# Expert layer: a router with held weights in 32-column groups, and the two experts chosen by quarters

**Trace summary.** How to read it: one execution, slowest core, us unless ns; L and a number is a source line. 1 busy time by engine, 2 the same in 40 slices (tenths; PEclk the granted TensorE clock), 3 DMA queues, 4 the chain that set the end, 5 groups by cost and what they waited for, 6 DMA issues and landing times. The chain is left out here.

```text
span 8523.7 us, 125863 instructions
## 1 busy us (share of the span) xinstructions
PE 7632.1 (90%) x41908; PEld 5495.3 (64%) x41908; DVE 6548.0 (77%) x7404; ACT 4581.3 (54%) x12756; POOL 6071.8 (71%) x3149
## 2 busy tenths in 40 slices
PE   6999999999996759999999999967999998888798
PEld 3444444444442348888888888835868778788775
DVE  5677676677674769999999999876878638999734
ACT  3445544545542457777777777513656614454404
POOL 1767766767772569999999999803868808999705
PEclk7999999999998769999999999978999989888888
DMA  6222222222212564444444444352000000000000
GB/s 173 45 57 49 52 52 57 52 50 49 49 37 113 211 209 109 103 107 108 108 107 107 104 109 109 99 231 81 25 22 23 33 37 21 1 1 1 22 9 21
DMA packets 517245, 628.66 MB, mean 74 GB/s; under 512 B 284104, under 2 KB 320464, under 8 KB 508816
## 3 DMA queue, kind: packets, MB, share of 16 engines
q1 hardware_dynamic: 516624, 620.94, 26.9%
HBM read 413.32 MB, written 173.81 MB: 69 GB/s over the span
## 5 line engine op out<-in xcount | busy, mean ns | idle before, releaser
L1684 POOL TENSOR_TENSOR m_c_h<-m_h,m_c 128x2048 f32<-128x2048 f32 x520 | 2341.4, 4578 | 44.9 <-DVE m_h L1671 44.8
L1671 DVE TENSOR_TENSOR_SCAN m_h<-m_decay,m_ps_x 128x1024 f32<-128x1024 f32 x1040 | 2272.1, 2263 | 89.8 <-issue 59.2
L1584 PE MATMUL m_ps_y<-m_c_h,m_ident 128*128 128x256 f32 x8320 | 1981.2, 381 | 2.2 <-POOL m_c_h L1684 2.2
L1002 DVE TENSOR_REDUCE l_max_by_cell<-l_ps_all 128x32 f32<-128x512 f32 x2048 | 1321.5, 685 | 725.5 <-PE l_ps_all L792 718.8
L930 ACT ACTIVATE l_probs<-l_ps_all 128x512 f32<-128x512 f32 x2048 | 1077.2, 602 | 1224.1 <-PE l_ps_all L828 1223.3
L1584 PEld LDWEIGHTS m_ps_y<-m_c_h,m_ident 128*128 128x128 f32 x8320 | 1511.6, 190 | 175.1 <-POOL m_c_h L1684 4.5
L987 POOL TENSOR_TENSOR l_probs_added<-l_probs 128x512 f32<-128x512 f32 x704 | 902.9, 1282 | 670.1 <-ACT l_probs L930 666.2
L2698 POOL TENSOR_TENSOR s_late<-s_late,s_products 128x1024 f32<-128x1024 f32 x352 | 857.8, 2478 | 307.7 <-ACT s_products L2680 307.7
L2238 POOL TENSOR_TENSOR l_probs_low<-l_probs,l_probs_high 128x512 fp32r<-128x512 f32 x512 | 663.2, 1305 | 540.4 <-ACT l_probs_high L2221 530.3
L1608 ACT ACTIVATE m_b_diagonals<-m_steps,m_b_rows 128x32 fp32r<-128x32 f32 x4160 | 966.8, 306 | 3.2 <-DMA m_b_rows<-b_t 3.1
L2649 PE MATMUL s_ps_all<-s_m_parts,s_bins_high 128*128 128x256 f32 x4096 | 803.3, 298 | 155.8 <-DVE s_acc L2739 150.3
(11 more groups left out here) (390 smaller groups left out, 11672.6 us busy)
## 6 DMA issues: line engine op xcount, KB each, us to landing
m_delta_u<-du_t SPq DMA_DIRECT2D x1040, 128.0 KB, 3.6
m_c<-c_windows SPq DMA_DIRECT2D x130, 512.0 KB, 4.2
l_queries<-q_parts SPq DMA_DIRECT2D x192, 256.0 KB, 4.7
du_t<-m_delta_u_high SPq DMA_DIRECT2D x128, 256.0 KB, 3.0
du_t<-m_delta_u_low SPq DMA_DIRECT2D x128, 256.0 KB, 3.0
ys<-m_y SPq DMA_DIRECT2D x256, 126.0 KB, 4.8
m_direction<-ys SPq DMA_DIRECT2D x12, 2048.0 KB, 14.3
l_q_parts<-q_parts SPq DMA_DIRECT2D x32, 512.0 KB, 8.4
```

Source lines behind the costliest of these rows:

```text
L1002: dve.tensor_reduce(dst, src, AX.X, ALU.max).then_inc(max_taken, 1)
L1584: ins = pe.matmul(y_ps[:, group % 2, 0:DIRS * SPAN].rearrange("p (d t) -> p d t", d=DIRS), ident[:, :], ch[:, group % CH, :, n, :], start= ...
L1671: dve.tensor_tensor_scan(h[:, u % H, :], decay[:, pair % 2, ct, k % 2, :, :].rearrange("p n t -> p (n t)"), x_ps[:, u % X, :], 0.0, ALU.mu ...
L1684: pool.tensor_tensor(ch[:, group % CH, 2 * pair % DIRS:2 * pair % DIRS + 2, :, :].rearrange("p d n t -> p d (n t)"), h[:, 2 * pair % H:2 * ...
```

**Timings so far.**

| What | Value |
|---|---|
| median of three runs | 8542.6 us |
| the profiled execution: time, span | 8525.73 us, 8523.7 us |
| TensorE / VectorE / ScalarE / GpSimd busy, whole span | 90% / 77% / 54% / 71% |
| the stage `experts`: first logits to the end of the span | 8330.72 to 8523.7 us |
| logits on TensorE | 8330.72 to 8357.79 us |
| from the logits to the first matmul after the turned gates | 8357.82 to 8375.21 us |
| one block of the main loop from 8382 us on | 2.16 us: experts 4 x 0.43, the rest 4 x 0.11 |
| 8400 to 8450 us: TensorE / VectorE / ScalarE / GpSimd busy, granted clock | 50.00 / 27.30 / 30.31 / 42.01 us, 1.00 |

**Reference program.**

```python
def _L3_ffn_ref(x, router_w, router_b, expert_w, expert_b):
    B, N, D, C, E, K = (8, 8192, 128, 128, 8, 2)      # called with B = 2, N = 4096
    router_probs = jax.nn.softmax(x @ router_w + router_b, axis=-1)
    top_p, top_i = jax.lax.top_k(router_probs, K)
    top_p = top_p / jnp.sum(top_p, axis=-1, keepdims=True)
    expert_out = jnp.einsum('bnd,edc->bnec', x, expert_w) + expert_b
    gathered = jnp.take_along_axis(expert_out, top_i[..., None], axis=2)
    return jnp.einsum('bnk,bnkc->bnc', top_p, gathered)
...
t = t + _L3_ffn_ref(_ln_t(t), ...)
```

**Change tried.** The router's weights are padded with zeros to 32 columns and held; the tokens are streamed past them, 512 at a time. Four such matmuls write to four different groups of 32 rows (experts) of one bank, and four quarters of 2,048 tokens are made so. ScalarE and VectorE copy two quarters each to SBUF, and 16 matmuls against columns of the identity pick the eight rows of each group and turn them to token order. Of the chain that chooses the experts, only the bias, the maximum, the subtraction and the exponential still run over all blocks. The rest is cut into nine steps of one or two operations over 16 blocks (128 x 128 values): the first quarter is chosen ahead of the main loop, the others one step a block in blocks 2 to 10 of the quarter ahead of them, with their transpose in block 13 and its copy in block 14. Two copies of the whole probabilities and gates fall away.

```diff
@@ -3031,8 +3031,13 @@
     GROUP = P // E
     ON_VECTOR = 4
     PAIRS = BLK // 2
+    QUARTERS = BLK // GROUP
+    WIDE_E = P // QUARTERS
+    PICK_FROM, PICK_STEPS, TURN_AT, TURNED_AT = 2, 9, 13, 14
     with Mem(nc, stage) as m:
         eb = m.sb("expert_b", [P, GROUP, P])
+        rw_padded = m.sb("router_w_padded", [P, WIDE_E])
+        by_expert = m.sb("logits_by_expert", [P, QUARTERS, TW])
         gates_t = m.sb("gates_turned", [P, BLK // GROUP, P])
         pr = m.sb("probs", [P, BLK, E])
         rest, hit, key, gate = (m.sb(n, [P, BLK, E]) for n in ("rest", "hit", "key", "gate"))
@@ -3046,6 +3051,7 @@
         own = m.sem("own")
         logits, gated, shifted, expd, mixed, turned, turned_ok = (
             m.sem(n) for n in ("logits", "gated", "shifted", "expd", "mixed", "turned", "turned_ok"))
+        padded, routed, even_out, odd_out = m.sem("padded"), m.sem("routed"), m.sem("even_out"), m.sem("odd_out")
         cleared, bias_in = m.sem("cleared"), m.sem("bias_in")
         x_ok, late_ok, early_ok, joined, accd = (m.sem(n) for n in ("x_ok", "late_ok", "early_ok", "joined", "accd"))
         slot_stored = [m.sem(f"slot_stored{i}") for i in range(4)]
@@ -3066,8 +3072,23 @@
 
         @block.tensor
         def _(pe):
-            for t in range(BLK):
-                ins = pe.matmul(lg_ps[:, t * E:(t + 1) * E], xs[:, t * P:(t + 1) * P], rw[:, :], start=True, stop=True)
+            def turn_gates(c):
+                pe.wait_ge(gated, c + 1)
+                pe.transpose(gt_ps[:, c * P:(c + 1) * P], gates[:, c * P:(c + 1) * P], ident[:, :]).then_inc(turned, 1)
+
+            pe.wait_ge(padded, 1)
+            for c in range(QUARTERS):
+                for g in range(QUARTERS):
+                    n = QUARTERS * c + g
+                    o = ex_ps[g * WIDE_E:(g + 1) * WIDE_E, c // 2, c % 2 * TW:(c % 2 + 1) * TW]
+                    ins = pe.matmul(o, rw_padded[:, :], xs[:, n * TW:(n + 1) * TW], start=True, stop=True)
+                ins.then_inc(routed, 1)
+            for c in range(QUARTERS):
+                pe.wait_ge(odd_out if c % 2 else even_out, c // 2 + 1)
+                for q in range(QUARTERS):
+                    o = lg_ps[:, c * P:(c + 1) * P].rearrange("p (g q e) -> p q g e", g=QUARTERS, q=QUARTERS)[:, q, :, :]
+                    pick = ident[:, :].rearrange("p (g e) -> p g e", g=QUARTERS)[:, :, 0:E]
+                    ins = pe.matmul(o, by_expert[:, c, q * P:(q + 1) * P], pick, start=True, stop=True)
             ins.then_inc(logits, 1)
             for t in range(BLK):
                 if t >= 2:
@@ -3077,13 +3098,12 @@
                     o = ex_ps[:, t % 2, half * TW:(half + 1) * TW]
                     pe.matmul(o, xs[:, t * P:(t + 1) * P], ew[:, half * TW:(half + 1) * TW], start=True, stop=True)
                 if t == 0:
-                    pe.wait_ge(gated, 1)
-                    for c in range(BLK // GROUP):
-                        ins = pe.transpose(gt_ps[:, c * P:(c + 1) * P], gates[:, c * P:(c + 1) * P], ident[:, :])
-                    ins.then_inc(turned, 1)
-                    pe.wait_ge(turned_ok, 1)
+                    turn_gates(0)
                     pe.wait_ge(bias_in, 16 * GROUP)
-
+                if t % GROUP == TURN_AT and t // GROUP + 1 < QUARTERS:
+                    turn_gates(t // GROUP + 1)
+                if t % GROUP == 0:
+                    pe.wait_ge(turned_ok, t // GROUP + 1)
                 if t >= 2:
                     pe.wait_ge(x_ok, t - 1)
                 o = xt_ps[:, t % 2, 0:P]
@@ -3092,10 +3112,14 @@
 
         @block.scalar
         def _(act):
+            for c in range(0, QUARTERS, 2):
+                act.wait_ge(routed, c + 1)
+                act.activation(by_expert[:, c, :], ex_ps[:, c // 2, 0:TW], ACT.Copy).then_inc(even_out, 1)
             act.wait_ge(shifted, 1)
             act.activation(pr[:, :, :], rest[:, :, :], ACT.Exp).then_inc(expd, 1)
-            act.wait_ge(gated, 1)
             for t in range(BLK):
+                if t % GROUP == 0:
+                    act.wait_ge(gated, t // GROUP + 1)
                 pair, half = t // 2, t % 2
                 act.wait_ge(mixed, t + 1)
                 if pair >= 2:
@@ -3127,38 +3151,64 @@
         @block.vector
         def _(dve):
             own_chain = Chain(dve, own)
+            own_chain.link(dve.memset(rw_padded[:, :], 0.0))
+            dve.tensor_copy(rw_padded[:, 0:E], rw[:, :]).then_inc(padded, 1)
             dve.memset(eb[:, :, :], 0.0).then_inc(cleared, 1)
+            for c in range(1, QUARTERS, 2):
+                dve.wait_ge(routed, c + 1)
+                dve.tensor_copy(by_expert[:, c, :], ex_ps[:, c // 2, TW:2 * TW]).then_inc(odd_out, 1)
+
+            def wide(a, blocks):
+                return a[:, blocks, :].to_broadcast((P, blocks.stop - blocks.start, E))
+
+            def find_top(c, n, step):
+
+                own_blocks = slice(c * GROUP, (c + 1) * GROUP)
+                top, weights, found = (top1, pr, gate) if n == 0 else (top2, rest, key)
+                h, k = hit[:, own_blocks, :], key[:, own_blocks, :]
+                ranks = rank[:, :].rearrange("p (a e) -> p a e", a=1).to_broadcast((P, GROUP, E))
+                if step == 0:
+                    own_chain.link(dve.tensor_reduce(top[:, own_blocks, :], weights[:, own_blocks, :], AX.X, ALU.max))
+                    own_chain.link(dve.tensor_tensor(h, weights[:, own_blocks, :], wide(top, own_blocks), ALU.is_equal))
+                if step == 1:
+                    own_chain.link(dve.tensor_tensor(k, h, ranks, ALU.mult))
+                    own_chain.link(dve.tensor_reduce(best[:, own_blocks, :], k, AX.X, ALU.max))
+                if step == 2:
+                    own_chain.link(dve.tensor_tensor(h, k, wide(best, own_blocks), ALU.is_equal))
+                    own_chain.link(dve.tensor_tensor(found[:, own_blocks, :], h, wide(top, own_blocks), ALU.mult))
+
+            def take_gates(c, step):
+
+                own_blocks = slice(c * GROUP, (c + 1) * GROUP)
+                if step < 3:
+                    find_top(c, 0, step)
+                if step == 3:
+                    own_chain.link(dve.scalar_tensor_tensor(rest[:, own_blocks, :], hit[:, own_blocks, :], -2.0, pr[:, own_blocks, :], ALU.mult, ALU.add))
+                if 3 <= step < 6:
+                    find_top(c, 1, step - 3)
+                if step == 6:
+                    own_chain.link(dve.tensor_tensor(gate[:, own_blocks, :], gate[:, own_blocks, :], key[:, own_blocks, :], ALU.add))
+                if step == 7:
+                    own_chain.link(dve.tensor_tensor(tot[:, own_blocks, :], top1[:, own_blocks, :], top2[:, own_blocks, :], ALU.add))
+                    own_chain.link(dve.reciprocal(inv[:, own_blocks, :], tot[:, own_blocks, :]))
+                if step == 8:
+                    dve.tensor_tensor(gate[:, own_blocks, :], gate[:, own_blocks, :], wide(inv, own_blocks), ALU.mult).then_inc(gated, 1)
+
+            def copy_gates(c):
+                dve.wait_ge(turned, c + 1)
+                dve.tensor_copy(gates_t[:, c, :], gt_ps[:, c * P:(c + 1) * P]).then_inc(turned_ok, 1)
+
+            everything = slice(0, BLK)
             dve.wait_ge(logits, 1)
-
-            def wide(a):
-                return a[:, :, :].to_broadcast((P, BLK, E))
-
             lg = lg_ps[:, :].rearrange("p (t e) -> p t e", e=E)
             rbw = rb[:, :].rearrange("p (a e) -> p a e", a=1).to_broadcast((P, BLK, E))
-            rkw = rank[:, :].rearrange("p (a e) -> p a e", a=1).to_broadcast((P, BLK, E))
             own_chain.link(dve.tensor_tensor(pr[:, :, :], lg, rbw, ALU.add))
             own_chain.link(dve.tensor_reduce(best[:, :, :], pr[:, :, :], AX.X, ALU.max))
-            dve.tensor_tensor(rest[:, :, :], pr[:, :, :], wide(best), ALU.subtract).then_inc(shifted, 1)
+            dve.tensor_tensor(rest[:, :, :], pr[:, :, :], wide(best, everything), ALU.subtract).then_inc(shifted, 1)
             dve.wait_ge(expd, 1)
-            own_chain.link(dve.tensor_copy(rest[:, :, :], pr[:, :, :]))
-            for n, top in enumerate((top1, top2)):
-
-                own_chain.link(dve.tensor_reduce(top[:, :, :], rest[:, :, :], AX.X, ALU.max))
-                own_chain.link(dve.tensor_tensor(hit[:, :, :], rest[:, :, :], wide(top), ALU.is_equal))
-                own_chain.link(dve.tensor_tensor(key[:, :, :], hit[:, :, :], rkw, ALU.mult))
-                own_chain.link(dve.tensor_reduce(best[:, :, :], key[:, :, :], AX.X, ALU.max))
-                own_chain.link(dve.tensor_tensor(hit[:, :, :], key[:, :, :], wide(best), ALU.is_equal))
-                own_chain.link(dve.tensor_tensor(key[:, :, :], hit[:, :, :], wide(top), ALU.mult))
-                if n == 0:
-                    own_chain.link(dve.tensor_copy(gate[:, :, :], key[:, :, :]))
-
-                    own_chain.link(dve.scalar_tensor_tensor(rest[:, :, :], hit[:, :, :], -2.0, rest[:, :, :], ALU.mult, ALU.add))
```

(15 more changed lines are left out.)

**Effect.** The kernel needs nearly the same time, 0.39% less.

The changed kernel takes 8504.2 us, the median of 16 runs (8491.2 to 8544.2); the kernel before takes 8543.7 us in 16 runs of the same comparison (8520.8 to 8577.4). The ratio is 0.9961 with a 95% interval of 0.9946 to 0.9977: faster by 0.39%, about 33 us, with 20 to 46 us as the interval. It is the ratio of the means, 8510.0 and 8543.2 us; the medians lie 39.5 us apart. The profiled execution took 8497.5 us, its span is 8495.5 us.

The account below looks back on a forecast made before the run. The prediction took the last stage as one serial path of engines, then a TensorE-bound main loop; router 16 us less and choice 8.7 us less, together 25 us: 8542.6 - 25 = 8518 us, range 8508 to 8529.

Parts of the forecast that it names:

- Router, forecast 11 us, 16 less: Router ahead of the main loop: streaming, picks, padding and last copy estimated at 11 us (8 to 15), 16 us less.
- The step that the groups run side by side: Router streaming: 512-column sets in 32-row groups start 0.45 us apart; eight sets take 3.6 us at full clock, about 7 at half.
- the 6.8 us priced for them at the slow end: Router's 32 instructions that pick and turn: 6.8 us at the old 0.211 us each, half of it if the clock stays up.
- Choice, forecast 5.9 us in place of 14.6: First quarter's choice ahead of the loop: operations about 5.1 us, transpose and copy 0.8; 5.9 in place of 14.56, 8.7 less.
- The seventeen operations: Choice over a quarter: 0.29 us for each 128 x 128 operation, less for the two narrow ones, about 5.1 us.
- Loop, forecast no wait of TensorE: Main loop: 27 blocks get at most two more VectorE operations, 0.6 us against 0.99 us idle, so TensorE should not wait.
- the three transposes of 0.11 us inside the loop: Main loop, TensorE: the three later transposes cost what the first point no longer pays.

**Why the prediction was right, and where it was not.**

**The main cause.** The kernel became faster because two steps that stood alone on the path ahead of the main loop got shorter: the router from 27.1 to 9.1 us and the choice of the experts from 14.6 to 6.3 us. The whole last stage went from 194.2 to 169.3 us. The prediction said 25 us and 8518 us; the stage gave 24.9. That it is so near is partly luck, as misses cancelled: the router gave 1.7 us more than forecast and blocks 0 and 1 gave 0.4 unforeseen, while the choice gave 0.5, the loop 1.1 and the end of the program 0.3 us less. Run alone, the new router made the stage 16.9 us shorter and the new choice 8.1 us, 25.0 together. The timed median, 8504 us, is 14 us under the forecast and 4 us under the lower end of its range; by the ratio, 0.9961, it is 33 us of gain, a time of 8509 us, with 20 to 46 us as the interval, which holds the stage's 25.

**Router, forecast 11 us, 16 less.** Measured 9.1 us and 0.4 more ahead of it for the padding, 17.7 less. The step that the groups run side by side was right: with the weights padded to 128 columns and every matmul through the whole array, the streaming took 15.7 us in place of 5.3. The forecast left open whether the clock would be full or half, and its 11 us lay in between. The clock was 0.62 and 0.74 of full speed while streaming, and full for the 32 picking instructions, which took 3.7 us; the 6.8 us priced for them at the slow end, by the old router's 0.211 us each, did not come.

The old router was slow for two reasons. It needed 128 instructions of 8 columns, and it ran at half clock, 1.2 GHz. With 32 columns in each of the 128 instructions it was the same: 27.0 us, at 0.50 but for the first 2.4 us. Put right behind the streaming, the old router's instructions ran at full clock for 5.2 us at 0.104 us each, then fell back and took 22.4 us in all.

How the 18 us divide between clock and form depends on the order in which they are counted. By an estimate, the old form at 0.104 us would take 13.3 us, so that the clock is 14 of the 18 us and the form 4. The new form at half clock would take 7.2 us for the streaming (3.6 at full clock) and 6.8 for the picks at 0.211, 14 us, so that the form is 13 and the clock 5. No run held either form at the other's clock; what the runs show is that the old form did not keep the full clock even where it was given it, and that the new one had it: its streaming ends at full clock, and its 32 short instructions are done 3.7 us later, sooner than the 5.2 us for which the old router's had it. The Trainium skill (TensorE: Matmul & The Clock Gate, Part 1: The HAM clock gate) says that activity releases the throttle. The trace agrees for the streaming; for the short instructions it does not, as some 25 us of them without a gap ran at 0.50.

**Choice, forecast 5.9 us in place of 14.6.** Measured 6.3 us. The seventeen operations were priced at 0.29 us or less, which is 4.9 us at most and not the 5.1 that the forecast added; they took 5.4, as each has a gap of 0.02 to 0.03 us behind it. The transpose and its copy took 0.9 us in place of 0.8.

**Loop, forecast no wait of TensorE.** This step failed; the loop became 1.1 us longer. It took the operations that moved into the loop at 0.3 us each and at most two in a block, so that they would need 0.6 us of the 0.99 us that VectorE stood idle. Both were wrong. In block 5 of a quarter there are three, and beside GpSimd's adds an operation with two inputs in SBUF took up to 0.84 us. The timeline of the changed kernel shows VectorE and GpSimd in block 5, the weighing of block 6, and TensorE's next load of weights, for block 8:

```profile
8360.46 0.76 DVE L3186 SCALAR_TENSOR_TENSOR moe_rest<-moe_hit,moe_probs 128x128 f32<-128x128 f32 x1
...
8361.15 1.53 POOL L3144 TENSOR_TENSOR moe_acc<-moe_acc,moe_late_experts 128x256 f32<-128x256 f32 x2
...
8361.25 0.29 DVE L3171 TENSOR_REDUCE moe_top<-moe_rest 128x16 f32<-128x128 f32 x1
...
8361.57 0.45 DVE L3172 TENSOR_TENSOR moe_hit<-moe_rest,moe_top 128x128 f32<-128x128 f32 x1
...
8362.06 0.35 DVE L3222 TENSOR_SCALAR moe_even_experts<-moe_ps_expert_out,moe_gate 128x128 f32<-128x128 f32 x1
...
8362.84 0.34 DVE L3229 SCALAR_TENSOR_TENSOR moe_odd_experts<-moe_ps_expert_out,moe_gate,moe_odd_experts 128x128 f32<-128x128 f32 x1
...
8363.24 0.30 PEld L3099 LDWEIGHTS moe_ps_expert_out<-tail_expert_w,tail_xn 128*128 128x128 f32 x2 [0.18 <-DVE moe_odd_experts L3229]
```

The three operations held VectorE from 8360.46 to 8362.06, 1.60 us. The pair of block 4 just before them had taken 1.52 us (0.60 and 0.84 us). VectorE fell behind twice in a row, was done with block 6 at 8363.18, and TensorE, whose experts of block 8 need the buffer of block 6, waited for it. This happened three times, once a quarter. A later pair of 1.29 us, in block 7, came alone and TensorE did not wait.

The comparison took 0.29 us ahead of the loop, where GpSimd was idle, and in the loop the multiplication by the ranks 0.28 us between two of its adds and 0.59 during one. With GpSimd's adds cut to 8 of 128 columns, the three operations of block 5 took 0.28, 0.29 and 0.31 us, they fitted into VectorE's idle time with 0.17 us left, and TensorE's three waits were gone. The Trainium skill (GPSIMD Engine Reference, 8. Key points) says that GpSimd shares its SBUF interfaces with VectorE and contends with instructions of two SBUF inputs; the trace agrees: the last operation of the second choice, with two such inputs, took 0.77 us beside the full adds and 0.34 beside the small ones, and the reductions, with one input, kept their 0.29. The three waits are 0.77 us of the 1.10. The other 0.33 are the three transposes of 0.11 us inside the loop. The forecast named them, but had already counted what the first turning saves, 0.49 us in place of 1.13, in its 8.7 us for the choice, and did not take the 0.33 off.

**The total.** The 8 us by which the timed gain exceeds the stage's are not explained by any part of the change. The code ahead of the stage is the same, yet its time moves between executions. Its last two layer norms took 48.1 and 50.9 us in the trace of before and 38.3 and 41.1 us in that of after. Here are the stretches of the second one, first before and then after, with the clock behind the five engines:

```profile
8279.00:8300.00 21.00, 18.39 (x64) 12.28 (x64) 5.84 (x11) 4.57 (x8) 0.00 (x0) 0.69 0.00 1
8300.00:8329.00 29.00, 27.74 (x162) 21.03 (x161) 16.86 (x28) 6.26 (x12) 0.00 (x0) 0.87 0.00 1
```

```profile
8285.00:8305.00 20.00, 17.39 (x97) 11.74 (x96) 9.03 (x15) 5.64 (x11) 0.00 (x0) 1.00 0.00 1
8305.00:8326.00 21.00, 19.39 (x131) 14.75 (x129) 14.45 (x24) 5.20 (x10) 0.00 (x0) 1.00 0.01 1
```

It is the trace of before that stands out: in all seven others, with either half of the change alone too, the last 28.8 us ahead of the stage ran at 1.00, against 0.89 in it. Earlier parts of the same two traces differ by 16 us the other way. Single runs of one kernel spread over 50 us, and a range of 21 us for a median was narrower than that spread allows. Whether the change as a whole is worth 25 or 33 us in the long run stays open; the interval holds both.

**What to carry to other kernels.**

Where a matmul has few columns to stream and is limited by the weights it loads, hold the small side as weights, stream the large one, and put four such products side by side in 32-column groups; look at the granted clock of the old phase first, since up to half of its time may be the clock. A chain of small dependent operations on the critical path can be cut to the part that the next stage needs first, and the rest put into that stage's idle time. Count the operations of every block, not those of the average one, with the durations that operations on two SBUF tensors have beside a busy GpSimd, here up to 2.8 times those measured alone. Where two crowded blocks follow each other, the delay adds up.

**What the runs showed of the hardware.**

- TensorE's granted clock stood at 0.50 for some 25 us of short instructions without a gap, whether 8 or 32 columns were streamed, though it had come from a layer norm at 1.00 in the runs of 32 columns and of the new choice alone. During streaming of 512 columns it rose to 1.00, and the same short instructions right behind that had 1.00 for about 5.2 us.
- Four fp32 products in 32-column groups took about the time of one: 3.6 us of full clock for sixteen, against 14.0 through the whole array. The Trainium skill (TensorEngine Tiling (Array Packing), Theoretical Speedup) gives up to 4 times for a dimension of 32 or less; here it was 3.9.
- GpSimd's adds of 128 x 256 values stretched VectorE's two-input operations in SBUF from 0.29 us to as much as 0.84, while its reductions kept 0.29, its weighings, with one input in PSUM, 0.34 to 0.35, and GpSimd's own adds 0.72 to 0.73 us.
